# Causal mask of two heads: added by VectorE in PSUM instead of by TensorE matmuls

**Profiler page.** How to read it: one execution, slowest core, us unless ns; L and a number is a source line. 1 busy time by engine, 2 the same in 40 slices (tenths; PEclk the granted TensorE clock), 3 DMA queues, 4 the chain that set the end, 5 groups by cost and what they waited for, 6 DMA issues and landing times.

```text
span 665.9 us, 11628 instructions
## 1 busy us (share of the span) xinstructions
PE 590.8 (89%) x3612; PEld 392.1 (59%) x3612; DVE 373.9 (56%) x1034; ACT 329.6 (49%) x843; POOL 268.0 (40%) x389
## 2 busy tenths in 40 slices
PE   2767599999999999999999955999999859999985
PEld 1434366566666666666666633658757427867754
DVE  5546455656756667667666424234630764567565
ACT  2516357667676676676766731452352424143230
POOL 2226356666666676666666513122220230101001
PEclk9998989999999999999999995999999877999998
DMA  8213601101111111011111000000000000000011
GB/s 207 58 48 120 195 32 49 65 32 64 47 47 63 47 47 63 32 62 47 49 64 47 17 1 0 17 0 16 16 16 31 16 16 17 0 16 16 1 32 32
DMA packets 20902, 29.11 MB, mean 44 GB/s; under 512 B 3396, under 2 KB 10180, under 8 KB 20616
## 3 DMA queue, kind: packets, MB, share of 16 engines
q1 hardware_dynamic: 20872, 28.75, 13.1%
HBM read 8.03 MB, written 1.05 MB: 14 GB/s over the span
## 4 chain that ended last, share of the span: by engine, by line
PE 68%; DVE 9%; issue 8%; POOL 5%; DMA 4%; SPq 2%; ACT 2%; DVEq 1%; POOLq 0%; ACTq 0%
PE banks L932 12%; PE banks L939 11%; PE banks L1079 9%; PE banks L980 9%; PE banks L1102 7%; PE banks L989 4%; DMA rope_s<-rope_b 4%; PE banks L1160 2%; PE banks L921 2%; POOL rstd L403 2%; POOL probs L430 2%; PE banks L1142 1%; SPq L354 1%; POOL k_rot L422 1%; PE banks L914 1%
## 5 line engine op out<-in xcount | busy, mean ns | idle before, releaser
L770 ACT ACTIVATE probs<-banks,negmax 128x512 f32<-128x512 f32 (+3 forms) x256 | 132.0, 524 | 66.4 <-DVE negmax L557 63.5
L430 POOL TENSOR_SCALAR probs<-probs,recip 128x512 f32<-128x512 f32 (+3 forms) x256 | 132.7, 532 | 77.9 <-DVE recip L563 77.7
L557 DVE TENSOR_REDUCE negmax<-banks 128x2 f32<-128x1024 f32 (+3 forms) x128 | 102.3, 820 | 66.6 <-PE banks L932 66.5
L939 PEld LDWEIGHTS banks<-ident,probs 128*128 128x128 f32 x640 | 70.2, 142 | 72.5 <-issue 39.5
L939 PE MATMUL banks<-ident,probs 128*128 128x128 f32 x640 | 98.1, 284 | 11.3 <-POOL probs L430 10.8
L932 PE MATMUL banks<-k_rot,q_rot 64*128 64x256 f32 (+3 forms) x512 | 97.9, 481 | 3.4 <-POOL k_rot L422 3.4
L403 POOL TENSOR_TENSOR rstd<-vareps,minus_half 128x4 f32<-128x4 f32 x28 | 28.3, 1010 | 162.3 <-DVE vareps L508 162.3
L980 PE MATMUL banks<-pt,lat_now 128*64 128x256 f32 (+3 forms) x512 | 76.0, 439 | 0.0
L422 POOL TENSOR_TENSOR q_rot<-rope_a,rope_s 128x512 f32<-128x512 f32 x32 | 40.7, 1272 | 60.2 <-DMA rope_s<-rope_b 60.2
L781 ACT COPY pt<-banks 128x512 f32<-128x512 f32 x64 | 38.0, 593 | 39.1 <-PE banks L939 39.1
L551 DVE TENSOR_TENSOR rope_b<-banks,rope 128x512 f32<-128x512 f32 x64 | 44.0, 687 | 20.7 <-PE banks L910 13.6
(11 more groups left out here) (145 smaller groups left out, 923.8 us busy)
## 6 DMA issues: line engine op xcount, KB each, us to landing
rope_s<-rope_b SPq DMA_DIRECT2D x128, 128.0 KB, 2.0
xn<-xns SPq DMA_DIRECT2D x11, 256.0 KB, 2.3
w<-in_w SPq DMA_DIRECT2D x2, 768.0 KB
rope<-in_rope SPq DMA_DIRECT2D x4, 256.0 KB, 9.9
we<-in_we SPq DMA_DIRECT2D x2, 512.0 KB
out_x<-x_sb SPq DMA_DIRECT2D x4, 256.0 KB, 2.3
x_sb<-in_x SPq DMA_DIRECT2D x1, 768.0 KB, 6.5
wqk_raw<-in_wqk SPq DMA_DIRECT2D x2, 384.0 KB, 12.2
```

The source lines that it names most:

```text
L430: last = nc.gpsimd.tensor_scalar(cols, cols, recip[:, par, k, u:u + 1], 1.0, ALU.mult, ALU.mult)
L557: V.tensor_reduce(negmax[:, par, k], score_ps[k % 2][:, :, 0:n], AX.X, ALU.max, negate=True).then_inc(max_done, 1)
L770: last = A.activation(probs[par][:, u, query_tile_at(j):query_tile_at(j + 1)], score_ps[k % 2][:, u, 0:P * (j + 1)], ACT.Exp, bias=negmax[ ...
L939: last = tr(ps[:, at + (j - kt) * P:at + (j - kt + 1) * P], probs[m.parity(ahead)][:, u, query_tile_at(j) + kt * P:query_tile_at(j) + (kt ...
```

**Timings so far.**

| | before |
|---|---|
| time, median of 3 runs (lowest to highest) | 666.47 us (665.02 to 667.26) |
| the profiled execution: its time, its span | 667.76 us, 665.9 us |
| granted TensorE clock, mean over the span | 0.958 of full speed |
| TensorE matmul, busy | 590.8 us (89%) |
| VectorE, busy | 373.9 us (56%) |
| ScalarE, busy | 329.6 us (49%) |
| GpSimd, busy | 268.0 us (40%) |
| in the stretch 80 to 433 us (attention): PE, DVE, ACT, POOL busy | 332.7, 210.1, 218.4, 206.0 us |

**Computes.**

```python
q = q * cos + _rotate_half(q) * sin
k = k * cos + _rotate_half(k) * sin
scores = jnp.einsum('bhsd,bhtd->bhst', q, k) / jnp.sqrt(jnp.float32(D))
causal = jnp.triu(jnp.full((S, S), -jnp.inf, dtype=jnp.float32), k=1)
scores = scores + causal[None, None]
probs = jax.nn.softmax(scores.astype(jnp.float32), axis=-1).astype(q.dtype)
out = jnp.einsum('bhst,bhtd->bhsd', probs, v)
```

**Change tried.** The eight mask matmuls of a step (two for each k) go, and with them the two bf16 constants. The scores' matmuls start the accumulation themselves. VectorE adds the fp32 mask, held once for each head, to the diagonal block in PSUM in place, drains, and then takes the maximum. The mask must stand by query rows for that: TensorE transposes it once, ahead of its first other work, into PSUM, and VectorE copies it twice to SBUF.

```diff
--- before.py
+++ after.py
@@ -76,8 +76,7 @@
         minus_half = sb("minus_half", [P, NT])
         ident = sb("ident", [P, P])
         mask = sb("mask", [P, P])
-        identb = sb("identb", [P, P], BF16)
-        maskb = sb("maskb", [P, P], BF16)
+        mask_rows = sb("mask_rows", [P, 2, P])
 
 
         raw = ExitStack()
@@ -179,7 +178,7 @@
             "x0_in", "x_in", "wkd_in", "wqk0_in", "wqk_in", "rope_in", "wv_in", "ident_in", "mask_in"))
         late_in = sem("late_in")
         out_done = sem("out_done")
-        consts = sem("consts")
+        mask_ps, consts = sem("mask_ps"), sem("consts")
         pool_set = sem("pool_set")
         wkd_split = sem("wkd_split")
         wqk_hi, wqk_lo, wqk_lo2 = sem("wqk_hi"), sem("wqk_lo"), sem("wqk_lo2")
@@ -554,6 +553,9 @@
             def row_max(m, ahead, k):
                 par, n = m.parity(ahead), P * (NT - k)
                 m.wait(dve, score_done, 4, ahead, k + 1)
+                diagonal = score_ps[k % 2][:, :, n - P:n]
+                V.tensor_tensor(diagonal, diagonal, mask_rows[:], ALU.add)
+                dve.drain()
                 V.tensor_reduce(negmax[:, par, k], score_ps[k % 2][:, :, 0:n], AX.X, ALU.max,
                                 negate=True).then_inc(max_done, 1)
 
@@ -617,10 +619,9 @@
             xt_low(1)
             ln1_stats(3)
             ln1_centred(2)
-            dve.wait_ge(ident_in, 16)
-            V.tensor_copy(identb[:], ident[:])
-            dve.wait_ge(mask_in, 16)
-            V.tensor_copy(maskb[:], mask[:]).then_inc(consts, 1)
+            dve.wait_ge(mask_ps, 1)
+            for u in range(2):
+                V.tensor_copy(mask_rows[:, u], ring_ps[0][:, 0:P]).then_inc(consts, 1)
             dve.wait_ge(rope_in, 64)
             for c in range(1, B):
                 latent_low(c)
@@ -914,23 +915,17 @@
                     mm(out, w_hi[:, spot, cols], both, start=True, stop=False)
                     mm(out, w_lo[:, spot, cols], both, start=False, stop=True).then_inc(proj_done, 1)
 
-            def masks(m, ahead, k):
-                j = NT - 1 - k
-                m.wait(pe, exp_done, 4, ahead, k - 1)
-                for u in range(2):
-                    mm(score_ps[k % 2][:, u, j * P:(j + 1) * P], maskb[:], identb[:], start=True, stop=False,
-                       skip_group_check=True)
-
             def scores(m, ahead, k):
 
                 par, j = m.parity(ahead), NT - 1 - k
                 n = P * (j + 1)
+                m.wait(pe, exp_done, 4, ahead, k - 1)
                 if k == 0:
                     m.wait(pe, rope_add, 2, ahead, 2)
                 for u in range(2):
                     rows = slice(HD * u, HD * u + HD)
                     last = mm(score_ps[k % 2][:, u, 0:n], q_rot[par][rows, j * P:(j + 1) * P], k_rot[par][rows, 0:n],
-                              start=False, stop=True, skip_group_check=True)
+                              start=True, stop=True, skip_group_check=True)
                 last.then_inc(score_done, 1)
 
             def blocks(m, ahead, c, u, kt, at):
@@ -996,14 +991,12 @@
                 if m.exists(1):
                     transposed(m, 1, 0)
                 if m.exists(2):
-                    masks(m, 2, 0)
                     scores(m, 2, 0)
                 if m.exists(1):
                     transposed(m, 1, 1)
                 if m.exists(3):
                     project(m, 3, 1)
                 if m.exists(2):
-                    masks(m, 2, 1)
                     scores(m, 2, 1)
                 if m.exists(0):
                     for kt in (1, 3, 2, 0):
@@ -1012,8 +1005,6 @@
                     transposed(m, 1, 2)
                     transposed(m, 1, 3)
                 if m.exists(2):
-                    masks(m, 2, 2)
-                    masks(m, 2, 3)
                     scores(m, 2, 2)
                     scores(m, 2, 3)
                 if m.exists(1):
@@ -1028,6 +1019,8 @@
                 last.then_inc(xt_ps_done, 1)
 
             pe.wait_ge(ident_in, 16)
+            pe.wait_ge(mask_in, 16)
+            tr(ring_ps[0][:, 0:P], mask[:], ident[:]).then_inc(mask_ps, 1)
             x_transposed(0)
             pe.wait_ge(wkd_split, 1)
             for c in range(B):
@@ -1056,7 +1049,7 @@
                 last.then_inc(wout_ps, 1)
             pe.wait_ge(wout_done, NT)
             pe.wait_ge(u_out, B)
-            pe.wait_ge(consts, 1)
+            pe.wait_ge(consts, 2)
             over_pairs(pe, step, (1, 2, 4), tokens=True)
 
 
```

**Predicted.** The prediction took TensorE to bound the attention before the change, with VectorE's adds then making it wait. Its sum was 666.5 + 3 (steps) + 2.7 (start) + 1 (filling steps) = 673 us, range 664 to 684 us.

**After the run.** New time over old: 1.0142, so slower.

| | before | after |
|---|---|---|
| time, median (lowest to highest) | 665.84 us (665.02 to 667.26) | 675.52 us (674.26 to 676.49) |
| time after / time before | | 1.0142, 95% interval 1.0116 to 1.0168 |
| span of the profiled execution | 665.9 us | 674.7 us |
| TensorE matmul, busy | 590.8 us | 581.4 us |
| VectorE, busy | 373.9 us | 425.0 us |

The change makes the kernel 9.7 us (1.4%) slower. (The median of before has one run more than the table ahead.) TensorE did lose its work, 9.4 us of busy time, and VectorE got 51 us. The granted clock of the attention is the same, so the clock is no part of it.

The account below looks back on a forecast made before the run.

Parts of the forecast that it names:

- The gain: TensorE's chain in the attention: mask matmuls take 0.46 us of each step; if nothing else moved, 32 steps give back 15 us.
- The path of k = 0 and 1: Scores of k = 0 through VectorE and ScalarE's copy to the last transposes: copy ends 258.55 us, TensorE waits 0.5 us.
- The size of the step: Attention step: 10.23 us, the whole gain lost to the wait; put at 0.1 us more per step, 3 us in all.
- an allowance: Attention step: 10.3 us instead of 10.23 us if the drain costs somewhat more, so 0.1 us was put for each step.
- the 0.04 us: Attention step: excess of the forecast 10.23 us over the 10.19 us before, without the extra for a costlier drain.
- The adds of k = 2 and 3: VectorE in a step: room for 1.9 us more; only two of four adds stand in a path back to TensorE.
- The start: TensorE's first transposes wait for the mask until 10.1 us; with its own transpose 2.7 us later, nothing takes it up.
- The filling steps: Steps that fill the pipeline, where VectorE's maxima are waited for: the adds cost about 1 us.

**Why the prediction was right, and where its account of the step fell short.**

The prediction was 673 us with a range of 664 to 684 us, and a chance of 0.75 for slower. Measured: 675.52 us against 665.84 us, 9.7 us slower where 6.5 us were forecast. The main cause of the slowdown is that VectorE's adds, 0.5 us each with their drain, lengthen paths that come back to TensorE by more than the 0.45 us that TensorE saves in each step. A step takes 10.37 us in place of 10.19 us; without any add it took 9.75 us and the whole kernel 655.06 us (0.985 of before). On top of the steps come 2.9 us at the start and 1.9 us in the steps that fill the pipeline; 1.2 us less behind the attention, which is not explained, goes against them. In what follows, k = 0 to 3 are the four query tiles of a pair of heads in the order of the step, and the first and the last transposes are the first and the last group of transposed blocks that TensorE makes of the probabilities in a step.

- **The gain.** The prediction took the eight mask matmuls at 0.46 us of a step, all of it on the chain, since the chain of waits held only TensorE's matmuls there. Right: with the mask matmuls gone and no adds in their place a step took 9.75 us, 0.45 us less than before.
- **The path of k = 0 and 1.** It forecast that the copy in ScalarE behind the exponential of k = 1 would end 0.5 us after TensorE is ready for the last transposes. Right: they wait 0.47 us for it, in 26 steps between 100 and 380 us, 11.9 us in all, where they waited for no copy before.
- **The size of the step.** It forecast 10.23 us, and with an allowance 0.1 us more than before, 3 us in all. Too small: 0.18 us in nearly every step, 5.3 us from first to last output. The terms that were too small can be read from one step. From the start of VectorE's work on k = 0 to the exponential of k = 1 it took 4.34 us (259.66 to 264.00 us) against 3.32 us before, 1.02 us more and not 0.94: an add with its drain took 0.49 to 0.51 us from its start to that of the maximum, where 0.47 us were estimated. From there to the end of the copy it took 2.19 us, as before. The transposes began 0.05 us behind the copy's end (266.19 and 266.24 us), where the forecast had nothing, and from them to VectorE's work on the next k = 0 it took 3.79 us (to 270.03 us), 0.10 us less than the 3.89 us before, where the first mask matmuls had been put at 0.11 us. That is 0.08, 0.05 and 0.01 us on top of the 0.04 us.
- **The adds of k = 2 and 3.** Here a step of the argument failed. It said that VectorE has room for 1.9 us more in a step, and put only the first two adds on a path. The room is there (224 us busy of 280), but the other two adds stand on a path of their own: scores of k = 2, two adds and two maxima, VectorE's copy of the last transposed block, and the first transposes of the next step. With the adds of k = 2 and 3 alone the step took 10.37 us as well, and TensorE waited 10.6 us for that copy; with those of k = 0 and 1 alone it took 10.37 us too. The forecast did not suffer from this, since the path that it named holds the step at 10.37 us by itself and the missed one holds it no longer than that. That is luck: nothing in the argument kept the second path from being the longer one. Whoever had shortened the first path on this argument would have got nothing for the step: with the copy put forward in ScalarE, which shortened that path by 0.49 us, the kernel took 673.7 us and its steps 10.37 us. With that copy put forward and the adds of k = 2 and 3 given back to TensorE as mask matmuls, the step was still 10.28 us, held by a third path: the mask matmuls of k = 3 wait for the exponential of k = 1, whose banks they need.
- **The turns between batches.** Left out of the sum. VectorE makes two more copies there, and with four adds these steps took up to 11.5 us; before the change some of them took up to 11.0 us. Without the adds of k = 2 and 3 nearly all kept to 10.37 us, and the kernel took 672.07 us. What the turns add to the loss was not separated from the rest.
- **The start.** It forecast 2.7 us, from the mask's landing at 10.1 us, with nothing behind to take it up. Right: TensorE began at 10.26 us and the first projection came 2.9 us later than before. With the mask's transpose moved behind other work TensorE began at 7.46 us, the first projection came at 35.4 us in place of 38.4 us and the first output 2.8 us earlier; the kernel took 671.46 us, 4.1 us less by the medians, of intervals that overlap. The size of this term is partly luck, too: in the executions that wait for the mask TensorE began anywhere from 9.86 to 12.56 us.
- **The filling steps.** About 1 us was forecast, 1.9 us were measured from the first projection to the first output (38.6 us before, 40.5 us after). They are the adds': with all four left out it is 38.4 us again, with those of k = 0 and 1 alone 39.9 us. Against it stands 1.2 us less behind the last output, where the program is the same; it is not explained here.

For the cost of an add the Trainium skill has a formula: "VectorE: DVE Perf Modes", in the section on the TRN2 errata, gives an fp32 `tensor_tensor` add (N + 151) / 0.96 ns, which for N = 256 is an estimate of 424 ns. The trace agrees: the 128 adds took 408 to 433 ns, 423 ns in the median, with one input and the output in PSUM.

**What to carry to other kernels.**

Work moved off the busiest engine is paid for where the new work stands in order, not by the share of time that the other engine has free: follow each piece of it from the wait that starts it to the next wait of the busy engine, for every piece and not just the first. When a path turns out to be long, look for a second one of the same length before shortening it; leaving out each half of the new work, and then all of it, tells in three runs. A constant that the busiest engine prepares at the start should not stand ahead of its first real work if its data land late: here the wait was still there in full at the first output, and it differed from one execution to the next.

**What the runs showed of the hardware.**

- Without a drain between them, an instruction of VectorE began about 0.08 us before the one ahead of it had ended: rope_a at 261.91 us took 0.68 us, the add behind it began at 262.51 us. With the drain, the maximum began 0.07 us after the add's end (262.93 and 263.00 us). That is 0.15 us between the two starts; it compares neighbours in one row, and no run leaves out the drain alone. "VectorE: DVE Perf Modes" of the Trainium skill states in the section on two Vector instructions with no wait between them that a held instruction starts only when every earlier Vector instruction has finished. The maximum behind the drain agrees with a held start, and the add, 0.08 us early, with one that is not held.
- The mask's transfer landed at different times in different executions of nearly the same start: the matmul that waits for it began at 9.86 to 12.56 us in six traces.
- Two paths through different engines came out at 10.37 us within 0.01 us of each other. No run says that this is more than chance.
- TensorE's busy time between 100 and 380 us fell from 277.8 to 265.7 us with waits of up to 0.5 us in each step, and the granted clock stayed at 1.00.
